# A Mamba block's first row: B and C spread over the partitions by TensorE instead of through DRAM

## What was changed

Per step and engine the plans are rewritten; the core of it in the first row, per stage (TensorE, ScalarE, VectorE, GpSimd):

```diff
-    ("DT", 1): (-11.3, -13, None, None), ("DT", 2): (-11.3, -11.6, None, None), ("DT", 3): (-7.6, -5.5, None, None),
+    ("DT", 1): (-10.5, 3.51, None, None), ("DT", 2): (0.1, 3.82, None, None), ("DT", 3): (2.5, 6, None, None),
-    ("Z", 1): (-6.5, -0.7, None, None), ("Z", 2): (-0.9, 7.2, None, None),
+    ("Z", 1): (2, 4, None, None), ("Z", 2): (3.2, 6, None, None),
-    ("GATE", 0): (-3.5, 0.6, None, None), ("GATE", 1): (-3.5, 0.7, None, None), ("GATE", 2): (-3.5, 1.7, None, None),
+    ("GATE", 0): (5, 7, None, None), ("GATE", 1): (5.5, 8, None, None), ("GATE", 2): (6, 8, None, None),
-    ("LN", 1): (-16.1, -0.7, None, None), ("INTS", 0): (None, None, -2, None),
+    ("LN", 1): (-19.1, 2.2, None, None), ("INTS", 0): (None, None, -26.7, None),
+    ("SPREAD", 0): (-23.4, -1.1, None, None), ("SPREAD", 1): (-0.3, 0.1, None, None),
+    ("SPREAD", 2): (-0.2, 1.4, None, None), ("SPREAD", 3): (-0.1, 2.6, None, None),
```

Steps given to GpSimd (42 before, 43 after), and the four banks handed out by which was closed longest ago:

```diff
-    [(), (1, 5, 7), (0, 3, 5), (0, 1, 3, 6)],
+    [(7,), (5, 7), (0, 3, 5), (0, 1, 4, 6)],
-    [(3, 6), (2, 4, 6), (0, 1, 3, 7), (0, 4)],
-    [(0, 5, 6), (3, 6), (1, 3, 4, 6), (2, 6)],
+    [(3, 6), (2, 4, 6), (0, 1, 3, 7), (0, 4, 6)],
+    [(2, 4, 6), (3, 6), (1, 3, 4, 6), (2, 7)],
...
-                    bank = (spare if early and spare else closed).pop(0)
+                    bank = min(closed + (spare if early else []), key=lambda n: (last_closed[n], -n))
```

The spreading on TensorE, ScalarE and VectorE, the loads and the stores:

```diff
+                elif name == "SPREAD":
+                    part, pair = divmod(i, EARLY)
+                    wait_drained(pe, "XP", 0, row)
+                    if i:
+                        pe.wait_ge(spread_made, i)
+                    if i == 1:
+                        pe.wait_ge(drive_made, 1)
+                    for j in range(2):
+                        r = bc_row(pair) + 2 * part + j
+                        last = pe.matmul(decay_p[:, j, :], eye[0:GROUPS * GROUP, r:r + 1].to_broadcast([GROUPS * GROUP, P]),
+                                         xp_rows[:, :], start=True, stop=True)
+                    last.then_inc(spread_filled, 1)
...
+                elif name == "SPREAD":
+                    act.wait_ge(spread_filled, i + 1)
+                    nc.scalar.activation(BC[:, pair, 2 * part:2 * part + 2, :], decay_p[:, :, :], ACT.Copy).then_inc(spread_made, 1)
...
                 if g == 0:
-                    dve.wait_ge(first_b_in, 16)
+                    dve.wait_ge(du_made, 1)
+                    dve.wait_ge(spread_filled, 1)
+                    du_from, b_from = du(0), decay_p[:, :, :]
...
             for t in range(TT):
                 sp.dma_start(X(0)[:, t, :], x_v[0][:, t, :]).then_inc(first_x_in[t], 16)
-                if t == 1:
-                    sp.dma_start(eye[:, :], ident).then_inc(eye_in, 16)
+            sp.dma_start(eye[:, :], ident).then_inc(eye_in, 16)
...
-                sp.dma_start(rows_out[row].rearrange("r j l -> j r l"),
-                             xp_rows[:, None, :].to_broadcast([GROUPS * GROUP, REPLICAS, L])).then_inc(rows_stored, 16)
+                for n in range(GROUPS):
+                    low, high = GROUP * n + R, GROUP * (n + 1)
+                    sp.dma_start(rows_out[row][:, low:high, :].rearrange("r j l -> j r l"),
+                                 xp_rows[low:high, None, :].to_broadcast([GROUP - R, REPLICAS, L])).then_inc(rows_stored[n], 16)
```

XI 0 waits for each half of XHT on its own, and the 16 idle products at the start (WARM) read a zeroed tile instead of the identity:

```diff
-                        for j in range(KD):
-                            wait_drained(pe, "LN2", j, row)
-                    product(name, i, row, lambda c: W_in[:, c, i * P:(i + 1) * P], lambda c: XHT[:, c, :], KD)
+                    for c in range(KD):
+                        if i == 0:
+                            wait_drained(pe, "LN2", c, row)
...
-WARM = 3
+WARM = 16
...
-                        pe.matmul(yT[:, 0:P], eye[:, :], eye[:, :], start=True, stop=True)
+                        pe.matmul(yT[:, 0:P], DELTA[:, 0, 0:P], DELTA[:, 0, 0:P], start=True, stop=True)
```

More of the change, by code:

```diff
@@ L69 @@
-    ("DUP", 2): (None, 16.4, None, None), ("DUP", 3): (None, 24.3, None, None), ("INTS", 0): (None, None, -2, None),
+    ("STATS", 0): (None, None, -49.8, None), ("RSTD", 0): (None, None, None, -1.2),
+    ("NORM", 0): (None, None, -47.6, None), ("XN", 0): (None, None, -48.2, None),
+    ("SUM", 0): (None, -46.5, None, None), ("SUM", 1): (None, -44.3, None, None),
+    ("SUM", 2): (None, -42.7, None, None), ("SUM", 3): (None, -22.9, None, None),
[5 rows of a table added]
+    ("Z", 3): (7, 11.5, None, None), ("XSILU", 0): (None, -21.6, None, None), ("ZSILU", 0): (None, 12.7, None, None),
[5 rows of a table added]
@@ new lines @@
+    ("DIRECT", 1): (None, -1.8, None, None), ("DIRECT", 2): (None, 17, None, None),
+    ("DIRECT", 3): (None, 23.2, None, None), ("GATE", 0): (5, 7, None, None), ("GATE", 1): (5.5, 8, None, None),
+    ("GATE", 2): (6, 8, None, None), ("GATE", 3): (12.1, 14.8, None, None), ("GATE", 4): (16.9, 20.5, None, None),
+    ("GATE", 5): (17.9, 21.3, None, None), ("FFNSILU", 0): (None, 23.8, None, None),
+    ("UP", 0): (21.4, None, 24.5, None), ("UP", 1): (23.5, None, 25, None), ("UP", 2): (24.4, None, 26.3, None),
@@ new lines @@
+    ("UP", 3): (25.9, None, 27.4, None), ("UP", 4): (27.6, None, 28.6, None), ("UP", 5): (28.5, None, 29.3, None),
+    ("DOWN", 0): (29.8, None, None, None), ("DOWN", 1): (32.1, None, None, None),
+    ("DOWN", 2): (34.4, None, None, None), ("DOWN", 3): (35.7, None, None, None),
+    ("YGATE", 0): (None, None, 10.1, None), ("YGATE", 1): (None, None, 17.6, None),
+    ("YGATE", 2): (None, None, 25.8, None), ("YGATE", 3): (None, None, 35.6, None),
+    ("TURN", 0): (11.8, 14.9, None, None), ("TURN", 1): (18.5, 21.7, None, None),
@@ new lines @@
+    ("TURN", 2): (24.1, 27.5, None, None), ("TURN", 3): (32.6, 36.6, None, None),
+    ("OUT", 0): (32.1, None, None, None), ("OUT", 1): (35.4, None, None, None), ("OUT", 2): (36.3, None, 39.1, None),
+    ("OUT", 3): (36.5, None, 40.8, None), ("WARM", 0): (-90.5, None, None, None), ("DUP", 0): (None, 0.2, None, None),
+    ("DUP", 1): (None, 6.7, None, None), ("DUP", 2): (None, 15.9, None, None), ("DUP", 3): (None, 24.6, None, None),
+    ("INTS", 0): (None, None, -26.7, None), ("SPREAD", 0): (-23.4, -1.1, None, None),
@@ L70 @@
+    ("SPREAD", 1): (-0.3, 0.1, None, None), ("SPREAD", 2): (-0.2, 1.4, None, None),
+    ("SPREAD", 3): (-0.1, 2.6, None, None),
 }
@@ L98 @@
[L98 to L101, removed]
[1 row of a table added]
+    ("XSILU", 0): (None, -13.6, None, None), ("ZSILU", 0): (None, -4.5, None, None),
[4 rows of a table added]
@@ new lines @@
+    ("DIRECT", 0): (None, -7.2, None, None), ("DIRECT", 1): (None, 3.5, None, None),
+    ("DIRECT", 2): (None, 15.4, None, None), ("DIRECT", 3): (None, 26.9, None, None),
+    ("GATE", 0): (5.2, 10.8, None, None), ("GATE", 1): (6.3, 11.1, None, None), ("GATE", 2): (6.4, 11.9, None, None),
+    ("GATE", 3): (8.3, 13.3, None, None), ("GATE", 4): (17.6, 23.5, None, None),
+    ("GATE", 5): (18.7, 24.5, None, None), ("FFNSILU", 0): (None, 24.6, None, None),
+    ("UP", 0): (19.2, None, 22.7, None), ("UP", 1): (22.9, None, 24, None), ("UP", 2): (23.2, None, 25.5, None),
@@ new lines @@
+    ("UP", 3): (24.2, None, 26.7, None), ("UP", 4): (24.5, None, 27.3, None), ("UP", 5): (26.5, None, 30.1, None),
+    ("DOWN", 0): (31.3, None, None, None), ("DOWN", 1): (34.9, None, None, None),
+    ("DOWN", 2): (35.9, None, None, None), ("DOWN", 3): (38.1, None, None, None),
+    ("YGATE", 0): (None, None, 11.5, None), ("YGATE", 1): (None, None, 17.8, None),
+    ("YGATE", 2): (None, None, 26.7, None), ("YGATE", 3): (None, None, 33.2, None), ("TURN", 0): (9, 14, None, None),
+    ("TURN", 1): (18.7, 24, None, None), ("TURN", 2): (28.5, 31.6, None, None), ("TURN", 3): (32.5, 37.9, None, None),
@@ L102 @@
+    ("OUT", 0): (32.3, None, None, None), ("OUT", 1): (37.1, None, None, None), ("OUT", 2): (36, None, 38.8, None),
+    ("OUT", 3): (38.5, None, 40.3, None), ("DUP", 0): (None, -0.5, None, None), ("DUP", 1): (None, 8.3, None, None),
+    ("DUP", 2): (None, 15.1, None, None), ("DUP", 3): (None, 25, None, None),
 }
 THIRD_PLAN = {
-    ("STATS", 0): (None, None, -27.5, None), ("RSTD", 0): (None, None, None, -28),
-    ("NORM", 0): (None, None, -25.8, None), ("XN", 0): (None, -23.1, None, None),
+    ("STATS", 0): (None, None, -27.3, None), ("RSTD", 0): (None, None, None, -27.7),
@@ L107 @@
+    ("NORM", 0): (None, None, -25.8, None), ("XN", 0): (None, -21.6, None, None),
     ("SUM", 0): (None, -18.8, None, None), ("SUM", 1): (None, -18.3, None, None),
-    ("SUM", 2): (None, -17.5, None, None), ("SUM", 3): (None, -16.7, None, None),
[6 rows of a table removed]
+    ("SUM", 2): (None, -17.5, None, None), ("SUM", 3): (None, -17.5, None, None),
[6 rows of a table added]
     ("XSILU", 0): (None, -12.6, None, None), ("ZSILU", 0): (None, -5.6, None, None),
[1 row of a table removed]
[1 row of a table added]
     ("DT", 1): (-7.8, -3.7, None, None), ("DT", 2): (-1.3, 1.5, None, None), ("DT", 3): (0, 2.7, None, None),
```

(128 more changed lines are left out.)

58 lines of the change are left out of this document (1 added, 57 removed), and 77 rows, old and new, of tables (FIRST_PLAN, LAST_PLAN, SECOND_PLAN, THIRD_PLAN).

## The program it belongs to

```python
xz = xn @ W_in                       # 256 -> 2 * 512
xi, z = jnp.split(xz, 2, axis=-1)
xc = silu(conv4(xi) + conv_b)        # causal, per channel
x_dbl = xc @ W_xp                    # 512 -> 16 + 16 + 16
dt_lo, Bm, Cm = jnp.split(x_dbl, [16, 32], axis=-1)
delta = softplus(dt_lo @ W_dt + dt_bias)
def step(h, inp):                    # over 512 tokens; h is 512 x 16
    dA = jnp.exp(dt_t[..., None] * A)
    h = h * dA + (dt_t * u_t)[..., None] * B_t[:, None, :]
    y = jnp.einsum('bdn,bn->bd', h, C_t)
y = (y + xc * D_skip) * silu(z)
x = x + (y @ W_out + xn) + ffn(xn)   # ffn: silu(gate) * up, 768 wide
```

## Baseline

| | |
|---|---|
| median of 3 runs | 538.54 us (537.59 to 540.4) |
| profiled execution's own time | 541.17 us |
| its span, slowest core (core 0) | 539.1 us |
| spans of the cores | 532.0 to 539.1 us |
| VectorE busy | 481.6 us, 89% |
| TensorE busy (matmul) | 452.7 us, 84% |
| GpSimd busy | 419.8 us, 78% |
| ScalarE busy | 347.6 us, 64% |
| first scan starts | 43.80 us |
| chain that ended last | DVE 36%, PE 34%, issue 10%, ACT 9%, POOL 8%, DMA 1% |

### One profiled run, no edit

One profiled execution on the slowest core, in us unless ns is written; L12 is line 12 of the kernel. 1 busy time (PEld: TensorE's weight loads), 2 busy tenths in 40 slices (PEclk: granted clock), 3 DMA queues, 4 the chain that ended last, 5 costly groups with the idle time before them and its releaser, 6 DMA issues.

```text
span 539.1 us, 6135 instructions; the slowest of 8 cores (532.0 to 539.1 us)
## 1 busy us (share of the span) xinstructions
PE 452.7 (84%) x2136; PEld 316.9 (59%) x2136; DVE 481.6 (89%) x389; ACT 347.6 (64%) x499; POOL 419.8 (78%) x194
## 2 busy tenths in 40 slices
PE   5798566999999867699897988888878998969996
PEld 4254455577457744567446774647345785536885
DVE  4628999999889999999999899999999799999992
ACT  4468077698895655578986845668895844665600
POOL 1003688959989976857889898897989599999980
PEclk9877565888888999799997998899997799987887
DMA  7669600101388200101079500100269401000001
GB/s 191 199 182 295 226 1 0 39 1 40 114 244 262 84 20 20 39 1 40 1 221 287 194 21 20 41 0 1 64 204 272 162 21 59 1 0 0 1 1 39
DMA packets 17742, 48.64 MB, mean 90 GB/s; under 512 B 1776, under 2 KB 11440, under 8 KB 13744
## 3 DMA queue, kind: packets, MB, share of 16 engines
q1 hardware_dynamic: 17712, 48.26, 30.1%
HBM read 41.96 MB, written 6.29 MB: 89 GB/s over the span
## 4 chain that ended last, share of the span: by engine, by line
DVE 36%; PE 34%; issue 10%; ACT 9%; POOL 8%; DMA 1%; DVEq 1%; SPq 0%; ACTq 0%; POOLq 0%
DVE h L940 22%; PE yT L605 9%; PE general L501 9%; PE general L494 8%; POOL h L1009 6%; DVE drive L924 6%; DVE CPRE L856 3%; ACT decay L779 3%; POOL h L1024 2%; PE general L529 2%; ACT L632 2%; PE drive L494 1%; ACT decay_p L779 1%; DVE XN L847 1%; DVE YGT L899 1%
## 5 line engine op out<-in xcount | busy, mean ns | idle before, releaser
L1009 POOL TENSOR_TENSOR h<-h,BC 128x1024 f32<-128x1024 f32 x127 | 298.1, 2363 | 49.0 <-DVE h L940 47.5
L940 DVE TENSOR_TENSOR_SCAN h<-decay,drive 128x1024 f32<-128x1024 f32 x86 | 195.7, 2276 | 2.6 <-ACT decay L779 1.5
L605 PE MATMUL yT<-eye,h 128*128 128x128 f32 x1024 | 150.0, 300 | 32.2 <-POOL h L1009 16.3
L605 PEld LDWEIGHTS yT<-eye,h 128*128 128x128 f32 x1024 | 131.6, 155 | 67.7 <-issue 36.6
L924 DVE TENSOR_TENSOR drive<-du_p,BC 128x1024 f32<-128x1024 f32 x86 | 105.8, 1231 | 14.5 <-ACT du_p L737 7.2
L779 ACT ACTIVATE decay<-DELTA,negA 128x511 f32<-128x511 f32 x172 | 111.7, 709 | 1.5 <-DVE h L940 1.4
L940 DVE TENSOR_TENSOR_SCAN h<-decay_p,h 128x1024 f32<-128x1024 f32 x42 | 95.7, 2279 | 0.6 <-ACT decay_p L779 0.6
L779 ACT ACTIVATE decay_p<-DELTA,negA 128x511 f32<-128x511 f32 x84 | 54.4, 679 | 34.3 <-DVE h L940 34.2
L1024 POOL TENSOR_TENSOR h<-YGT,BC 128x1024 f32<-128x1024 f32 x24 | 56.7, 2361 | 7.8 <-PE yT L605 7.8
L494 PE MATMUL general<-XNT,W_g 128*128 128x512 f32 x96 | 52.3, 680 | 8.8 <-DVE XHT L906 7.1
L632 ACT ACT_TABLE_LOAD x44 | 56.5, 1283 | 1.5 <-PEq L1094 0.7
(11 more groups left out here) (91 smaller groups left out, 421.0 us busy)
## 6 DMA issues: line engine op xcount, KB each, us to landing
BC<-rows_out SPq DMA_DIRECT2D x31, 1024.0 KB, 7.5
rows_out<-xp_rows SPq DMA_DIRECT2D x4, 512.0 KB, 4.5
XHT<-out SPq DMA_DIRECT2D x4, 512.0 KB, 3.6
out<-XHT SPq DMA_DIRECT2D x8, 256.0 KB, 2.2
CPRE<-x SPq DMA_DIRECT2D x3, 512.0 KB, 10.6
out<-CPRE SPq DMA_DIRECT2D x3, 512.0 KB, 3.0
W_in<-w_in SPq DMA_DIRECT2D x2, 512.0 KB, 9.2
BC<-rows_out SPq DMA_DIRECT2D x2, 512.0 KB, 4.5
```

Source lines behind the costliest of these rows:

```text
L605: last = pe.matmul(yT[:, t * P:(t + 1) * P], h[:, (STEPS * b + s) % H_RING, j, t * P:(t + 1) * P], eye[:, :], is_transpose=True, start=(pa ...
L940: nc.vector.tensor_tensor_scan(h[:, g % H_RING, :, :].rearrange("p a b -> p (a b)"), decayed.rearrange("p a b -> p (a b)"), driven.rearran ...
L1009: nc.gpsimd.tensor_tensor(hs, hs, BC[:, n, 2:4, :], ALU.mult).then_inc(weighted, 1)
```

## Expected

ScalarE's order of work before the first scan was taken as the bound: 8.3 us from an earlier first scan, less 1.5 for added work, plus 1 given back, makes 7.8 us, 538.5 to 531 us; range 526 to 536.5 us.

## Measured

New time over old: 0.9889, so faster.

The kernel after the change took 532.68 us (median of 4 runs, 530.94 to 533.89) against 538.1 us beside it: a ratio of 0.9889 with a 95% interval of 0.9846 to 0.9931. It is 5.4 us faster. The profiled execution of after took 530.94 us with a span of 528.9 us on its slowest core; the one of before took 541.17 us. The two profiled executions lie 10.2 us apart: the one of before took longer than every timed run of its kernel, the one of after is the fastest run of its own.

What follows compares the result with a forecast made beforehand.

Steps and rivals of the forecast that it cites:

- The first scan starts 8.3 us earlier, at 35.5 us.: Before the first scan: shortening ScalarE's queue brings the first scan from 43.80 to about 35.5 us, 8.3 us earlier.
- 2 us up to the rows: Before the first scan: four XI banks, x ahead of the identity and XI on half XHT bring the rows to 26.5 us.
- B's way is now the short one.: Before the first scan: B of pair 0 needs no DRAM, only two matmuls, read from PSUM by the first drive.
- What it adds inside the first steps costs 1.5 us.: First eight steps: three spread copies of about 1.1 us and some 12 us of moved products mostly fit; spill costs 1.5 us.
- The low clock.: First steps: at TensorE's low clock of 0.65 the moved products don't fit and sums come late; part of the 542 us case.
- One us back for GpSimd's step and the smaller stores.: The drive that GpSimd takes over and the smaller stores give back 1 us.
- The strongest way to the other side: Moved products don't fit, scans stall, 12 us of products land in the full 110 to 160 us: 542 us; slower 0.05.

## Looking back

### Why the prediction was right, and where it was not

The forecast was 531 us, 526 to 536.5 us, 7.8 us faster; measured were 532.68 us and 5.4 us faster. The direction and the range hold, one term was much too small, one gain of about its size was not in the sum, and one cause was given credit that it doesn't earn.

**The main cause of the gain is that ScalarE reaches the first decays earlier, and two parts of about equal size bring it there.** One part is the moved work: three of four softpluses, a Z copy, an XNT copy and the gate products no longer stand ahead of the first scan. With this work put back in a kernel that is otherwise as after the change, but has all of B and C through DRAM, the time was 533.54 us instead of 528.72 us, and the median first scan started at 40.2 us instead of 35.7. The other part is what that kernel still has of the change: the handing out of banks, x loaded first, XI on half of XHT, smaller stores and the later rows' plans. It was 4.3 us faster than the kernel before (533.54 against 537.86 us), and its first scan started at 40.2 us instead of 44.6; 3.0 of these 4.4 us are there when the rows of B and C are copied. What each of these edits brings was not measured, except for the later rows' plans (about 2.5 us, below).

**The spread by TensorE, which names the change, is a cost.** With it taken out and all else kept the kernel took 528.72 us instead of 532.68 us (532.46 us in a second comparison); with only B spread it took 527.36 us. The sign of this is surer than its size, as the intervals of the ratios with and without the spread overlap (0.9846 to 0.9931, and 0.9767 to 0.9886). B of pair 0 through DRAM was there at 33.45 us and let the first scan start about as early. So the spread takes back most of what the moved work brings: a kernel with neither took 533.54 us, the kernel with both 532.46 us on the same chip.

Step by step:

- *The first scan starts 8.3 us earlier, at 35.5 us.* Right: 35.90 us on the slowest core, 35.4 to 36.0 us on its die, and 9.1 us earlier in the median over the cores. Most pieces were right too: rows of B and C at 26.96 us (forecast 26.5), table load 1.28, decays 1.33 us. Two were off. The forecast moved two Z copies behind the first scan; only one moved, of two ahead of it before (at 37.16 and 39.97 us) one is left (at 32.07 us). And it counted 2 us up to the rows, where the medians show 3.0 us: 0.8 us before the first convolution, 2.2 us from there to the copy of the rows. The Trainium skill, "ScalarE: Activation LUTs", section "What ACT_TABLE_LOAD costs", gives about 1283 ns for the load, and the trace agrees with 1283 ns as the mean of 48. The page adds about 1380 ns of drain to every switch; here the decays end at 49.79 us, the load starts at 49.81 us and the softplus behind it at 51.11 us, 1.30 us later, so the measurement counts and no such drain is to be seen.
- *B's way is now the short one.* The forecast took the spread as part of what allowed the early start. That part of it fell: with the spread taken out the first scan started at a median of 35.7 us, against 35.5 us with it. The rows are out earlier (3.0 us in the median), and the stores are smaller (128 KB each, 3.2 us to landing, where one store of 512 KB took 4.5); what each of the two brings was not measured. DRAM was only just early enough: in that kernel, on its slowest core, the first drive waited for the DMA until 33.45 us, while the first decays had begun at 31.25 us.
- *What it adds inside the first steps costs 1.5 us.* This is the term that was mis-sized. It counted the busy time of the spread copies and asked whether TensorE and ScalarE have room. They have: 29.78 and 26.86 of 35 us busy. But the four spreads form a ring of two engines: product, copy, next product, with the decays standing behind the copies in ScalarE's order. A round takes 4.95 us (product starts at 38.81 and 43.76 us), longer than the 3.69 us of a step, so four steps took 19.2 us instead of 14.8, and the median lead shrank from 9.1 to 4.9 us: 4.2 us, not 1.5. With only two of the four spreads the steps from the second scan on took 3.69 us again.
- *The low clock.* The forecast saw the clock of 0.65 as a danger for the sum of TensorE's work. It acts through latency instead: at a granted clock of 0.50 a spread of two rows took 3.75 us where it took 1.98 us at full clock. At full clock the round is shorter than a step: on three cores of the same execution whose clock stayed at 1.00 until at least 36 us, the second product took 1.98 us, the third started 3.18 us after it, and the first step took 3.69 us; on the four cores where the second product took 3.23 to 3.68 us, that step took 4.55 to 5.21 us. The Trainium skill, "TensorE: Matmul & The Clock Gate", section "What's actually happening", names two states of the clock, 1.2 and 2.4 GHz, set by how busy the engine has recently been. Core 3 agrees with the two levels: 0.50 all through 36 to 50 us, and 1.00 from 16 to 30 us. Cores 0 and 1 of the same execution also show a value between them, 0.81 in every microsecond from 27 to 34 us, at which the first spread product took 2.39 us. On core 3 the clock fell shortly before 35 us. What made it fall no row shows plainly: from 30 to 36 us the engine was busy 5.17 of 6 us at 0.90, and with the spread taken out the clock was 0.50 from 36 to 50 us as well.
- *One us back for GpSimd's step and the smaller stores.* Too small: with the new plan in the first row alone the kernel took 535.2 us instead of 532.68 us, so the plans and GpSimd steps of the later rows together bring about 2.5 us. The forecast had no term for these plans. The drive that GpSimd takes over is in the third row and so within the 2.5 us; what it brings by itself, and what the smaller stores bring, was not measured.
- *The strongest way to the other side*, sums coming late and the full stretch from 110 to 160 us taking 12 us of products more, didn't happen. That stretch was 48.9 of 50 us full on all eight cores before; after the change it was 48.2 to 48.7 us full on four of them, at the same clock of 0.81, and 42.7 to 44.3 us on the other four, at 0.93 to 0.97.

So two errors partly cancelled, and that the sum came near is in part luck. With the measured sizes the sum is 9.1 for the first scan, less 4.2 in the next four steps, plus 2.5 for the later rows: 7.4 us. Measured were 5.4 us; the 2 us between them lie within the interval of the ratio (about 2.3 us to either side). Not settled is why taking spreads out saved 4.0 us (all) and 5.3 us (only C's), while the fifth scan came only 2.4 and 2.8 us earlier. With only B spread, rows two to four took 341.0 us in the profiled execution instead of 343.5 us, which would fill the gap, but nothing in that kernel's later rows differs, and with no spread they took 343.4 us. With the same plans they took 344.5 us when the kernel after was profiled again, and 346.4 us with neither spread nor moved work, so one profiled execution does not settle 2 or 3 us in those rows.

### What to carry to other kernels

A shortcut that replaces a transfer by a product and a copy is priced by its round through the engines, not by its busy time: when the copy stands ahead of the work that the next step waits for, in one engine's order, every wait for the product is on the path. Ask first whether the transfer is what ends the wait; here it was the queue of work in front of the first decay, and moving that was worth 4.8 us, while the shortcut cost about 4. And run a kernel that leaves out the main ideas of a change and keeps its small edits: here these were worth 4.3 us. Read TensorE's granted clock in the stretch where a new product will stand, and price it at twice its time where that is 0.50, as it was here between waits for other engines.

### What was not expected of the hardware

The warm-up products at the start now end before the layer norm is ready. On core 3 they ended at 6.36 us and the engine was idle for 2.42 us; on core 0 of the same execution they ran slower, ended at 7.7 us, and left 1.1 us. Windows of core 3, then of core 0:

```profile
8.70:16.00 7.30, 6.70 (x16) 3.22 (x17) 2.93 (x11) 3.42 (x6) 0.61 (x1) 0.77 0.98 285
```

```profile
8.70:16.00 7.30, 6.69 (x20) 3.32 (x21) 4.57 (x13) 5.46 (x9) 0.62 (x1) 0.98 0.97 260
```

On core 3 the first XI products ran at a clock of 0.50 from 11 to 14 us, and the first convolution started at 15.56 us; on core 0 they ran at 1.00, and it started at 13.87 us. On both the first half of XHT was there at about 11 us. So up to 1.7 us of the first convolution's start hang on the clock of those products; the first scan started only 0.5 us apart on the two cores (35.90 and 35.40 us), as core 0's clock read 0.81 later on. The length of the idle time doesn't settle it alone: in this execution the clock fell with 2.42, 2.45 and 3.14 us of it (cores 3, 2 and 6) and held with 1.10 to 1.17 us (cores 0, 1 and 4), but it also fell with 1.36 us (core 5) and held with 2.02 us (core 7). That longer warm-up products would keep the 1.7 us on all cores was not tried.
